# Two attentions of a gated block: keys stacked chunk by chunk, queries behind the third key product, and first maxima over two banks

### What does this kernel compute?

```
x: 2048 x 256, ctx: 1601 x 256 (keys and values of both attentions)
x = x + tanh(g_xattn[0]) * attn0(layernorm(x), ctx)   # 16 heads of 16, biases, -slope*|distance| added to the scores
x = x + tanh(g_ffn[0])   * (mx_quantize(layernorm(x)) @ mx_quantize(W).T + bias)
x = x + tanh(g_xattn[1]) * attn1(layernorm(x), ctx)   # 16 heads of 64, no bias
x = x + tanh(g_ffn[1])   * moe(layernorm(x))          # 8 experts, top 2
attn: q = y @ Wq, k, v = ctx @ Wk, ctx @ Wv; softmax(q k / sqrt(d) + bias) v, then @ Wo
```

### What does the change do?

SyncE loads the query weights ahead of the third context chunk. The key copies of the first group go in three parts (columns 0 to 401, to 801, to 1601) as their products are evacuated; the low halves go through GpSimd's queue, the high halves of the first queries through SyncE's, the low halves of the queries through GpSimd's ahead of its clearing of the value tile. TensorE turns x behind two key products and computes the queries behind the third; ScalarE and VectorE follow that order. The first maxima run chunk by chunk, and some clock-keeping products are added. In the second attention the 16 first maxima become eight over two banks each, in other banks, so that the fills among them have other banks and other waits.

```diff
-            load(WQ0[:, :, :], a["wq0"].rearrange("(k p) n -> p k n", p=P), wq0_loaded)   # behind the context
+                if i == 2:
+                    load(WQ0[:, :, :], a["wq0"].rearrange("(k p) n -> p k n", p=P), wq0_loaded)
...
+        FIRST_STACK = [(slice(0, 401), 2, stacked_first[0]), (slice(401, 801), 4, stacked_first[1]), (slice(801, C), 2 * NCH, stacked[0])]
...
-            sp.wait_ge(k0_hi, NCH)
-            stack(0, slice(0, half), stacked_first, NCH)
-            sp.wait_ge(k0_hi, 2 * NCH)
-            stack(0, slice(half, C), stacked[0], 2 * NCH)
+            for i, (cols, steps, done) in enumerate(FIRST_STACK):
+                sp.wait_ge(k0_hi, steps)
+                stack(0, cols, done, ((K0H, HIGH), (K0H, AGAIN)))
+                if i == 0:
+                    sp.wait_ge(q0_hi, KC)
+                    for to in (HIGH, LOW):
+                        for j in range(2):
+                            load(QP[64 * j + to:64 * j + to + D0, 0:2, :], QHIGH[D0 * j:D0 * j + D0, :, :], q0_first)
...
+            stack_low(0)                       # GpSimd: two copies of the low key halves of a part
+            pool.wait_ge(q0_lo, KC)
+            spread_queries(0, ((QLOW, AGAIN),))
+            stack_low(1)
             pool.wait_ge(ctx_high, NCH)
             pool.wait_ge(ctx_low, NCH)
             nc.gpsimd.memset(V0[:, :, :, D0:32], 0.0).then_inc(cleared, 1)
...
+            stack_low(2)
+            for n in range(1, L0.iters):
+                spread_queries(n, ((QHIGH, HIGH), (QHIGH, LOW), (QLOW, AGAIN)))
...
             pe.wait_ge(w0_low, 1)
-            for s in K0_PARTS[0]:              # range(0, 4)
+            for s in range(2):
                 keys0(s)
             turn(Y, BANK[7], 0).then_inc(yt_done, 1)
-            for s in K0_PARTS[1]:              # range(4, 6)
-                keys0(s)
+            keys0(2)
             pe.wait_ge(wq0_loaded, 16)
             pe.wait_ge(yt_evac, 1)
             queries0()
-            for s in K0_PARTS[2]:              # range(6, 8)
+            for s in range(3, 2 * NCH):
                 keys0(s)
...
             for k in range(L0.pairs):
                 maxima0(0, k)
+                if k >= KT:
+                    keep_clock(EBANK, WARM_FIRST)      # 2
...
             pe.wait_ge(v0_evac, KT)
+            keep_clock(BANK[5], WARM_SCORES)           # 5
             attention0()
...
-        FIRST_K = [[1, 0, 1, 0], [6, 3, 6, 3], [6, 3, 2, 6]]
-        FIRST_V = [0, 1, 2, 0, 1, 2, 0, 1, 2, 2, 4, 4]
-        FIRST_Q = [7, 5, 2]
+        FIRST_K = [[1, 0, 1, 0], [6, 3, 6, 3], [6, 2, 6, 2]]
+        FIRST_V = [0, 1, 2, 0, 1, 2, 0, 1, 2, 2, 7, 6]
+        FIRST_Q = [7, 5, 5]
...
+        FIRST_PAIRS = (BANKS[0], BANKS[2])
+            def first_pair_max(k):
+                i, qt, ch = chunk_of(1, 0, 2 * k)
+                dve.wait_ge(mx_scored[1], k + 1)
+                nc.vector.tensor_reduce(MX[:, i, qt, ch:ch + 2], FIRST_PAIRS[k % 2][:, :, 0:SPAN], axis=AX.X,
+                                        op=ALU.max).then_inc(mx_reduced[1], 1)
...
+            def first_pair(k):
...
+                elif k >= 2:
+                    pe.wait_ge(mx_reduced[1], k - 1)
+                for b in range(2):
+                    i, qt, ch = chunk_of(1, 0, 2 * k + b)
+                    c0, at = ch * (C // NCH), slice(TC * i + P * qt, TC * i + P * qt + P)
+                    last = mm(FIRST_PAIRS[k % 2][:, b, 0:SPAN], QA[:, 0, at], KAB[0][:, 0, i, c0:c0 + SPAN], start=True, stop=True)
                 last.then_inc(mx_scored[1], 1)
...
             for c in range(L1.chunks):
-                chunk(0, c)
+                if c % 2 == 0:
+                    first_pair(c // 2)
...
             turn_maxima(1, 0)
-            pe.wait_ge(kv_hi, 2 * (2 * NCH + 3))
-            pe.wait_ge(k_copied, 2)
+            pe.wait_ge(q1_hi, 6)
+            pe.wait_ge(q1_lo, 4)
             queries1(2)
```

More of the change, by code:

```diff
@@ L238, in program @@
         k0_mm, k0_hi, k0_lo = sem("k0_mm"), sem("k0_hi"), sem("k0_lo")
-        stacked_first = sem("stacked_first")
+        stacked_first = [sem(f"stacked_first{i}") for i in range(2)]
         stacked = [sem(f"stacked{n}") for n in range(L0.iters)]
@@ L271, in chunk_of, with maxima_before1 @@
             return i, qt, ch
+        def maxima_before1(n):
+            return L1.pairs + L1.chunks * (n - 1) if n else 0
         def maxima_of(n, k):
             if n == 0:
-                half, h, ch, qt = k // 8, k // 4 % 2, k // 2 % 2, k % 2
-                return h, qt, NCH // 2 * half + ch
+                return k // NT % 2, k % NT, k // (2 * NT)
             return k // (NT * NCH), k // NCH % NT, k % NCH
@@ L307, in program @@
         v0_bank = lambda t: BANK[3 + (t + 1) % 3]
-        K0_PARTS = (range(0, 4), range(4, 6), range(6, 2 * NCH))
+        FIRST_LOWS = [sem(f"first_lows{i}") for i in range(3)]
+        q0_first = sem("q0_first")
+        FIRST_STACK = [(slice(0, 401), 2, stacked_first[0]), (slice(401, 801), 4, stacked_first[1]), (slice(801, C), 2 * NCH, stacked[0])]
         W1_SLOTS = {3: (0, 0), 6: (0, 1), 9: (1, 0), 12: (1, 1)}
@@ L313, in program @@
         K1_SLOTS = {5: 0, 7: 1, 9: 2, 11: 3}
-        WARM_START, WARM_SPREAD, WARM_OUT, WARM_NORM, WARM_HIGH = 13, 4, (5, 1), 16, 3
+        WARM_FIRST, WARM_SCORES, WARM_START, WARM_SPREAD, WARM_OUT, WARM_NORM, WARM_HIGH = 2, 5, 13, 4, (5, 1), 16, 3
         FSLOTS = (0, 1, 2, 4, 6, 7, 8, 10, 12)
@@ L381, in _, with stack @@
             load(XTAB[:, :, :], a["crossing"], xtab_loaded)
[L384 to L387, removed]
+            def stack(n, cols, done, parts=((K0H, HIGH), (K0H, AGAIN), (K0L, LOW))):
+                for src, to in parts:
                     for j in range(2):
@@ L390, in stack @@
                         load(KP[at:at + D0, 2 * n:2 * n + 2, cols], src[own:own + D0, :, cols], done)
-            half = CHUNKS[NCH // 2][0]
-            sp.wait_ge(k0_hi, NCH)
-            stack(0, slice(0, half), stacked_first, NCH)
-            sp.wait_ge(k0_hi, 2 * NCH)
-            stack(0, slice(half, C), stacked[0], 2 * NCH)
+            for i, (cols, steps, done) in enumerate(FIRST_STACK):
[6 more added lines that the diff above has]
+                            load(QP[64 * j + to:64 * j + to + D0, 0:2, :], QHIGH[D0 * j:D0 * j + D0, :, :], q0_first)
             load(BO[:, :], a["bo0"], bo_loaded)
             load(FFB_ROW[:, :], a["ffn_b"], ffb_loaded)
+            sp.wait_ge(k0_lo, 2 * NCH)
             for n in range(1, L0.iters):
@@ L477, in _, with stack_low, spread_queries @@
             inverse_root(0)
+            def stack_low(i):
+                cols, steps, done = FIRST_STACK[i]
+                pool.wait_ge(k0_lo, steps)
+                for j in range(2):
+                    at = 64 * j + LOW
+                    nc.gpsimd.dma_start(KP[at:at + D0, 0:2, cols], K0L[D0 * j:D0 * j + D0, :, cols]).then_inc(FIRST_LOWS[i], 16)
+            def spread_queries(n, parts):
+                for src, to in parts:
+                    for j in range(2):
+                        at, own = 64 * j + to, 32 * n + D0 * j
+                        nc.gpsimd.dma_start(QP[at:at + D0, 2 * n:2 * n + 2, :], src[own:own + D0, :, :]).then_inc(q0_spread[n], 16)
+            stack_low(0)
+            pool.wait_ge(q0_lo, KC)
+            spread_queries(0, ((QLOW, AGAIN),))
+            stack_low(1)
             pool.wait_ge(ctx_high, NCH)
@@ L482, in _ @@
             nc.gpsimd.memset(V0[:, :, :, D0:D0 + 1], 1.0).then_inc(cleared, 1)
+            stack_low(2)
+            pool.wait_ge(q0_hi, KC)
+            for n in range(1, L0.iters):
+                spread_queries(n, ((QHIGH, HIGH), (QHIGH, LOW), (QLOW, AGAIN)))
+            pool.wait_ge(cleared, 5)
             nc.gpsimd.memset(QB[:, :, :].rearrange("p a c -> p (a c)").bitcast(F32), 0.0).then_inc(cleared, 1)
             pool.wait_ge(cleared, 6)
[L487 to L494, removed]
             for v in range(2):
@@ L577, in w1_to_high @@
                 if (v, k) == (0, 0):
-                    act.wait_ge(stacked_first, 96)
+                    for done in stacked_first:
+                        act.wait_ge(done, 64)
+                    for done in FIRST_LOWS:
+                        act.wait_ge(done, 32)
                     for n in range(L0.iters):
-                        act.wait_ge(stacked[n], 96)
+                        act.wait_ge(stacked[n], 96 if n else 64)
                 nc.scalar.activation(W1H[:, v, k, :], W1S[:, v, k, :], ACT.Copy, scale=WSCALE).then_inc(w1_high, 1)
@@ L731, in _, with context_high @@
             nc.scalar.activation(FIRST[:, :], IDF[:, 0:1], ACT.Copy).then_inc(table_loaded, 1)
-            for i, (c0, w) in enumerate(CHUNKS):
+            def context_high(i):
+                c0, w = CHUNKS[i]
                 act.wait_ge(ctx_loaded[i], 16)
@@ L736, in _ @@
                 nc.scalar.activation(CTH[:, :, c0:c0 + w], CT[:, :, c0:c0 + w], ACT.Copy).then_inc(ctx_high, 1)
```

(76 more changed lines are left out.)

### What did one profiled run look like?

How to read it: one execution, slowest core, us unless ns; L and a number is a source line. 1 busy time by engine, 2 the same in 40 slices (tenths; PEclk the granted TensorE clock), 3 DMA queues, 4 the chain that set the end, 5 groups by cost and what they waited for, 6 DMA issues and landing times.

```text
span 407.1 us, 12019 instructions; the slowest of 8 cores (403.3 to 407.1 us)
## 1 busy us (share of the span) xinstructions
PE 376.9 (93%) x5140; PEld 274.0 (67%) x5140; DVE 299.9 (74%) x510; ACT 241.4 (59%) x455; POOL 168.3 (41%) x175
## 2 busy tenths in 40 slices
PE   5939899999999997899999999999999998999997
PEld 5515433333344775567898888988889766788886
DVE  7747979796958578888878688787887788547443
ACT  2522268888787247676857678676776573225442
POOL 6195000188600400559764656646566692000000
PEclk9877869999999999999999999999999998999999
DMA  7548133233000104100213111131211600000000
GB/s 200 133 94 163 35 105 105 79 106 103 2 2 3 43 2 142 43 2 20 87 42 107 42 53 54 44 107 42 62 46 42 206 4 2 2 2 2 1 2 26
DMA packets 15709, 23.97 MB, mean 59 GB/s; under 512 B 1899, under 2 KB 11116, under 8 KB 15656
## 3 DMA queue, kind: packets, MB, share of 16 engines
q1 hardware_dynamic: 14472, 22.54, 20.0%
q0 software_dynamic: 768, 0.39, 0.4%
q10 hardware_dynamic: 416, 0.28, 0.3%
HBM read 16.81 MB, written 0.26 MB: 42 GB/s over the span
## 4 chain that ended last, share of the span: by engine, by line
PE 68%; DVE 12%; POOL 6%; ACT 5%; DMA 4%; issue 3%; SPq 0%; POOLq 0%; ACTq 0%; DVEq 0%
PE banks L1202 44%; PE banks L1437 9%; PE banks L1374 4%; POOL ACC L549 4%; PE banks L1353 3%; DMA U<-ctx_t 3%; ACT PB L660 3%; DVE MX L914 3%; PE banks L1328 3%; DVE MX L922 2%; PE banks L1208 2%; PE banks L1466 1%; DVE WQ L992 1%; DVE U L992 1%; ACT U L642 1%
## 5 line engine op out<-in xcount | busy, mean ns | idle before, releaser
L549 POOL TENSOR_TENSOR ACC<-ACC,PB 128x512 f32<-128x512 f32 (+1 forms) x77 | 106.8, 1387 | 59.7 <-DVE ACC L977 32.1
L914 DVE TENSOR_REDUCE MX<-banks 128x1 f32<-128x400 f32 (+1 forms) x128 | 69.0, 569 | 31.3 <-PE banks L1202 30.8
L676 ACT ACTIVATE PB<-banks 128x512 f32<-128x512 f32 (+1 forms) x104 | 61.1, 595 | 25.2 <-PE banks L1202 24.1
L922 DVE TENSOR_REDUCE MX<-banks 128x2 f32<-128x802 f32 x64 | 61.6, 989 | 19.0 <-PE banks L1331 10.2
L660 ACT ACTIVATE PB<-banks 128x512 f32<-128x512 f32 (+1 forms) x104 | 55.5, 596 | 16.9 <-PE banks L1353 13.2
L1437 PE MATMUL banks<-PB,R 128*64 128x256 f32 (+1 forms) x312 | 42.7, 386 | 0.0
L1202 PE MATMUL banks<-QA,R 128*64 128x256 f16 x312 | 40.7, 277 | 0.8 <-ACT PB L676 0.5
L1202 PE MATMUL banks<-QB,R 128*64 128x256 f16 x312 | 40.7, 276 | 0.0
L1202 PE MATMUL banks<-W1H,CTH 128*64 128x128 f16 (+2 forms) x338 | 37.1, 219 | 0.0
L1202 PE MATMUL banks<-W1H,CTL 128*64 128x128 f16 (+2 forms) x338 | 37.1, 219 | 0.0
L1202 PE MATMUL banks<-W1L,CTH 128*64 128x128 f16 (+2 forms) x338 | 37.0, 219 | 0.0
(11 more groups left out here) (195 smaller groups left out, 819.1 us busy)
## 6 DMA issues: line engine op xcount, KB each, us to landing
S<-w SPq DMA_DIRECT2D x14, 512.0 KB, 5.4
R<-R SPq DMA_DIRECT2D x12, 200.1 KB, 3.1
U<-W1H SPq DMA_DIRECT2D x12, 100.1 KB, 3.5
U<-ctx_t SPq DMA_DIRECT2D x3, 400.0 KB, 10.4
R<-wk SPq DMA_DIRECT2D x2, 512.0 KB, 4.2
R<-wv SPq DMA_DIRECT2D x2, 512.0 KB, 3.5
WQ<-wq SPq DMA_DIRECT2D x2, 512.0 KB, 4.2
WO<-wo SPq DMA_DIRECT2D x2, 512.0 KB, 3.9
```

Source lines behind the costliest of these rows:

```text
L549: nc.gpsimd.tensor_tensor(out=ACC[0:kr, n % 2, :], in0=ACC[0:kr, n % 2, :], in1=PB[0:kr, s % PR, :], op=ALU.add).then_inc(p_added, 1)
L676: nc.scalar.activation(PB[0:kr, s % PR, :], SBANK[s % 2][0:kr, :], ACT.Exp, scale=L1.scale).then_inc(exp_done[1], 1)
L914: nc.vector.tensor_reduce(MX[:, i, qt, ch:ch + 1], MBANK[c % 2][:, 0:w], axis=AX.X, op=ALU.max).then_inc(mx_reduced[1], 1)
L922: nc.vector.tensor_reduce(MX0[:, h, qt, :, ch], BANKS[PLACE0["m", n, k]][:, :, 0:SPAN], axis=AX.X, op=ALU.max).then_inc(mx_reduced[0], 1)
```

### How fast was the old version?

| what | value |
|---|---|
| time, three runs | 408.07 to 408.53 us, median 408.21 |
| profiled execution | 408.85 us, span of its slowest core 407.1 |
| span of the 8 cores | 403.3 to 407.1 us |
| TensorE busy | 376.9 us (93%) |
| VectorE busy | 299.9 us (74%) |
| ScalarE, GpSimd busy | 241.4 us (59%), 168.3 us (41%) |
| granted TensorE clock at 10 to 23, 23 to 30, 30 to 46, 46 to 52, 124 to 170 us | 0.87, 0.62, 0.85, 0.72, 1.00 |
| maxima over two banks (L922, 802 values) | 989 ns each |
| maxima over one bank (L914, 400 values) | 569 ns each |

### What did the forecast say?

TensorE was taken to bound the kernel as a whole, but not the two short stretches changed. 408.2 - 7 (first attention's start) - 1 (its scores), second attention zero, gave 400.2 us, range 397.0 to 404.2.

### Did it help?

The kernel now needs 1.5% less time.

The changed kernel takes 402.12 us (median of four runs, 402.08 to 402.97) against 408.37 us for the kernel before: a ratio of 0.9849, with a 95% interval of 0.9831 to 0.9868, so it is 6.25 us faster. All times are from executions in the faster of two states; one execution of the kernel before (457.5 us) and one of the kernel without the added clock-keeping products (424.3 us) were in the slower one and are left out.

A forecast was written before the change was run, and what follows sets the result against it.

The forecast's parts named there:

- The main cause: Start of first attention: TensorE idles 6.81 us until GpSimd clears the value tile, then issues the query copies, and the last lands.
- The two terms of that 7: First attention: first score products start about 5 us earlier; a further 2 us come back before the maxima end.
- The step that missed: Second attention: double maxima take 0.3 to 0.5 us off, third query product begins some 0.6 us later; counted as zero.
- The step on the clock products: First attention's scores: added clock-keeping products sit in waits; scores at 51.56 (0.61 us for four) run faster, about 1 us.
- The strongest case against: First attention's start: earlier query weights and smaller copies land late, first scores stay near 29 us; about 409.5 us, slower 0.05.

### Why was the prediction right on the whole, and where it missed?

It forecast 400.2 us in a range of 397.0 to 404.2, from 7 us at the start of the first attention, 1 us behind it, and nothing in the second attention. Measured were 402.12 us, against 408.37 before.

**The main cause was right.** Before, TensorE stood idle for 6.81 us behind its last key product, because the copies of the first queries were issued by GpSimd only after it had cleared the value tile, and the last of them had to land. With the copies put back there, the queries still computed early, the kernel took 412.11 us and TensorE waited 8.41 us. With the copies on the new queues but the queries computed late, it took 407.01 us and TensorE waited 3.55 us. Both together take the wait away but for 0.3 to 0.6 us on four cores: where it lay open, the way from the end of the query product to the first score product was 5.6 us, and five key products of 1.02 us now stand in it. The copying of the keys in three parts and the earlier load of the query weights were not tried alone, so their share in this is not shown.

On the slowest cores the first score product came at 23.58 instead of 29.48 us, and the first maxima of the first attention ended at 42.28 instead of 49.51: 7.2 us, where 7 was forecast. The two terms of that 7 were off in opposite ways: the earlier start was put at 5 us and gave 5.9, the way from there to the end of the maxima was put at 2 and gave 1.3. That second part goes with the clock, which was 0.62 at 23 to 30 us before and 1.00 after; how much of it the clock alone makes is not shown.

The Trainium skill says of a DMA on GpSimd's path, on its page "DMA: Bandwidth & Descriptors" (section on the anatomy of one DMA), that about 2.0 us of it are fixed whatever the size. The changed kernel's trace lies half a microsecond above that for these 16 KB copies: a median of 2.5 us from issue to landing through GpSimd. Through SyncE, another path, it was 1.8.

```profile
U<-ACC POOLq DMA_DIRECT2D x20, 16.0 KB, 2.5
...
U<-ACC SPq DMA_DIRECT2D x4, 16.0 KB, 1.8
```

**The step that missed is the second attention, counted as zero.** It was to gain 0.3 to 0.5 us by taking eight maxima over two banks in place of sixteen over one, and to lose some 0.6 us as the third query product waits for the second's low half. With the second attention put back as it was before, the kernel took 400.91 us; so the changed one costs about 1.2 us. Two terms were wrong.

- The gain was 0.03 us. The maxima themselves shrank from 8.38 to 8.19 us, but the first of them began 0.17 us later, as it waits for two products in place of one. The forecast of 7.9 us took the double maxima as back to back. In the trace TensorE set their pace with its pairs and the work between them, and the last one ended 1.25 us behind TensorE's last product, where the last single one ended 0.6 us behind. By the Trainium skill's page "VectorE: DVE Perf Modes" (section on the TRN2 errata) an instruction from PSUM to SBUF pays 120 cycles besides its elements, 125 ns at 0.96 GHz; eight fewer would be an estimated 1.0 us. By that rule 400 and 802 elements take an estimated 542 and 960 ns; the traces have 569 and 990, near it for one instruction, but the maxima together shrank by 0.19 us.
- The wait was sized right, 0.63 us on the product itself, but what follows it was left out. On six of eight cores TensorE's clock fell to 1.2 GHz at or just behind the wait. The stretch from the end of these first maxima to the end of the next group's grew from 15.56 us to between 16.9 and 17.8 on those six, against 16.2 on the two cores that kept 2.4 GHz. With the third queries in another bank, so that the wait falls away while the double maxima stay, the clock held, the stretch was 15.56 us on all cores and the kernel took 400.71 us. With the wait kept and the idle time around it filled with clock-keeping products, the clock held too, and the kernel took 401.72 us.

The two levels are those of the clock gate that the Trainium skill's page "TensorE: Matmul & The Clock Gate" describes (part 1). The trace shows them as a granted clock of 0.50 and 1.00.

**The step on the clock products was wrong in its reason, and its sum is not confirmed.** They were said to sit in waits, and the first scores were to run faster by about 1 us. The five ahead of the scores delay them by 1.2 us on a core that would have kept its clock. Without them and the six between the last of the first maxima the clock falls on single cores, and the kernel took 404.0 us, 1.9 us more. The stretch from the end of the first maxima to the second attention's first queries shrank by 1.7 us between the slowest cores, but by 0.5 between the medians of the eight. On the four cores of the kernel before on which four of the first score products took 0.4 us it was 109.3 to 109.4 us, as on five cores after; on the four on which they took 0.61 it was 110.1 to 111.0. So 1 us is what a core gets back whose clock had fallen there, and not what every core gains.

The terms of the slowest cores add up: -7.2 - 1.7 + 2.2 = -6.7, beside spans of 407.1 and 400.3 us. The strongest case against, that the earlier query weights would hold up the context and leave the start at 29 us, did not come: they landed 7.9 us after their issue, and the last key product ended at 23.6 us.

### What carries over to other kernels?

A small copy between on-chip tiles can cost what several matrix products cost, from evacuation to landing: count its way to the consumer (5.6 us here), put that much independent work behind its producer, and issue it on a queue where nothing long stands ahead of it. Doing only one of the two did not do it: the queries early but their copies behind the clearing lost 3.7 us, and the copies moved but the queries late brought 1.4, at the edge of the noise. When buffers are given new places, look for the wait that the sharing makes: a wait of 0.6 us that TensorE meets right behind another idle time cost up to 2.2 us in all here, as the clock fell with it, and not on every core. Halving the number of reductions saved next to nothing here, where another engine set the pace and the larger last step stood alone at the end.

### What did the runs show that was not expected?

- The same idle time (1.61 us, then 0.63 us) left the clock at 2.4 GHz on two cores and let it fall on six of the changed kernel, in one and the same execution; with the 1.61 us alone it held on all eight.
- Clock-keeping products in a wait are not free: five cost 1.2 us on cores that did not need them, and nine around the turned maxima overran the wait by 0.71 us.
- Later on the clock parts the cores as well. Between 328 and 340 us it fell to 1.2 GHz on five cores of the changed kernel and held on three; from the end of the second group's maxima to the end of the span the five took 221.0 to 221.2 us and the three 219.6. Which core is the slowest hangs on this too, so differences of 1 us between two kernels need all eight cores.
